# u of the low-rank term: loaded by rows and transposed on TensorE, or loaded transposed by single elements

## The chip, the cores and the metric

The kernel runs on the eight cores of one Trainium2 chip, with the same program on each and no traffic between them. The metric is the time of one execution in device microseconds, of the slowest core. Three runs of the kernel before gave a median of 89.06 us (88.94 to 89.14).

## The reference, cut to what matters

Four sequences of 1024 rows and 128 channels go through a layer norm, an attention of 16 heads of 8 channels each (keys, queries and values are the normed rows times a vector, or the rows themselves), a residual sum, a second layer norm and a feed-forward layer of 512 hidden channels.

```python
x = x + attention(layernorm(x))
h = bitlinear(n, w_fc) + gate * (n @ v.T @ fast_b.T @ u.T)   # n = layernorm(x)
r = max(h, 0)
x = x + bitlinear(r * r, w_proj)
```

`bitlinear` multiplies by a matrix that is rounded to -1, 0, 1 and scaled by row. u is 512 x 16 numbers of four bytes, fast_b is 16 x 16, v is 16 x 128. The low-rank term depends on weights alone, so the kernel adds the product gate * u * fast_b * v to the rounded w_fc once, before it multiplies any row with it.

## The kernel before, in words

Each core has half a sequence of queries (512 rows) and all 1024 rows as keys. The heads are taken in four groups of four. Group 0 runs first, straight from transposed rows; groups 1 to 3 need operands (KT and QT) that twelve copies from one place of the on-chip memory to another put in order.

The work of the attention is a pipeline. TensorE makes scores (line 513 for group 0, `score`, line 576, for the others), ScalarE takes their exponentials (line 447), and TensorE multiplies them with the values (`pv`, line 593). After group 0 comes a list of units, two banks of scores each. The loop of TensorE over them (lines 694 to 703) does this at every odd unit n: it waits until the exponentials of unit n are there, issues the scores of two units further ahead, does `other_work(n)`, and then the products of units n - 1 and n. So TensorE is a few units ahead of ScalarE at the scores, and other work that is put into the loop stands between scores and products.

`other_work` carries what the feed-forward layer needs of TensorE, at fixed unit numbers. `LOW_RANK_AT` (line 127) has the three steps of the low-rank product, at n = 3, 7 and 11: transpose u, multiply with fast_b, multiply with v. All three use one bank of the accumulator memory, and between them VectorE copies the bank out (`low_rank_factors`, lines 996 to 1003). Then `centre_weights` adds the product to w_fc, and at n = 17 and 25 TensorE transposes w_fc and w_proj.

All loads of weights are issued by SyncE, one after the other on one queue: rows of x, the two vectors rot and ent (128 numbers each, one per partition), fast_b, u, v, gate, w_fc, w_proj (lines 328 to 336). The second half of x is issued by ScalarE. After the loads the same SyncE queue issues the copies `move` (lines 338 to 351): it first waits until VectorE has split the keys (line 344), issues KT of pairs 0 to 2, waits for the queries (line 346), issues QT of pairs 0 and 1, and then the rest. The first scores of group 1 wait for the four copies of its pairs (line 571).

TensorE's first low-rank step waits for u and fast_b together (`s_fbu`, line 606), the second for v and gate.

Of the kernel before, what the change touches and what calls it, by code (L numbers as in the profile page):

```python
# [13 lines left out]
ALU = mybir.AluOpType  # L14
# [5 lines left out]
P = 128  # L20
# [29 lines left out]
HID, RANK = 512, 16  # L50
HC = HID // P
# [72 lines left out]


OUT_AT = [33, 41]
LOW_RANK_AT = [3, 7, 11]
W_AT = [17, 25]
FFN_T_AT = 43
FFN_H_AT = 45  # L130
# [3 lines left out]
def build(nc, x_in, rot, ent, fast_b, w_fc, w_proj, u_in, v_in, gate, out):  # L134
    with ExitStack() as ctx:
        def sb(name, shape, dt=F32):
            return ctx.enter_context(nc.sbuf_tensor(name, shape, dt))

        def sem(name):
            return ctx.enter_context(nc.semaphore(name))  # L140
# [3 lines left out]
        def bank(i):  # L144
            return psum[:, HALF * i:HALF * (i + 1)]

        o_bank, aux_ps = bank(7), bank(6)
# [58 lines left out]
        ident = sb("ident", [P, P])  # L206
# [10 lines left out]
        above, below = sb("w_above", [P, 2, HID]), sb("w_below", [P, 2, HID])  # L217

        ws, wh, wnh = (sb(n, [P, HC + 1]) for n in ("ws", "wh", "wnh"))
        u_sb = sb("u_sb", [P, HC, RANK])  # L220
        v_sb = sb("v_sb", [RANK, C])
        fb_sb = sb("fb_sb", [RANK, RANK])
        uT, ufbT = sb("uT", [RANK, HID]), sb("u_fast_b_transposed", [RANK, HID])
        gate_c = sb("gate_c", [RANK, 1])
# [13 lines left out]
        s_fbu = sem("s_fast_b_and_u_loaded")  # L238
        s_lw = sem("s_low_rank_weights_loaded")
# [24 lines left out]
        s_lt = sem("s_low_rank_product")  # L264
        s_lr = sem("s_low_rank_copied")
# [55 lines left out]
        def load_rows(engine, i):  # L321
            engine.dma_start(X[:, OT * i:OT * (i + 1), :],
                             x_in[OWN * i:OWN * (i + 1), :].rearrange("(p t) c -> p t c", p=P)).then_inc(s_x[i], 16)


        @block.sync
        def _(sp):
            load_rows(sp, 0)
            for column, src in ((rot_c, rot), (ent_c, ent)):
                sp.dma_start(column[:, :], src.rearrange("h (d o) -> (h d) o", o=1)).then_inc(s_wr, 16)  # L330
            sp.dma_start(fb_sb[:, :], fast_b).then_inc(s_fbu, 16)
            sp.dma_start(u_sb[:, :, :], u_in.rearrange("(t p) r -> p t r", p=P)).then_inc(s_fbu, 16)
            sp.dma_start(v_sb[:, :], v_in).then_inc(s_lw, 16)
            sp.dma_start(gate_c[:, :], gate.rearrange("(a b) -> a b", a=1).to_broadcast([RANK, 1])).then_inc(s_lw, 16)
            sp.dma_start(wfc[:, :, :], w_fc.rearrange("(t p) c -> p t c", p=P)).then_inc(s_w, 16)
            sp.dma_start(wpj[:, :], w_proj).then_inc(s_w, 16)

            def move(rows, places, pairs):
                for x in pairs:
                    c = D * HEADS[1 + x // GP][2 * (x % GP)]  # L340
                    sp.dma_start(rows[:, x, :], places[c:c + 2 * D, :, :]).then_inc(s_moved[x // GP], 16)

            sp.wait_ge(s_preset, 2)
            sp.wait_ge(s_ks, 1)
            move(KT, KS, range(0, GP + 1))
            sp.wait_ge(s_qs, 1)
            move(QT, QS, range(0, GP))
            move(KT, KS, range(GP + 1, 2 * GP))
            move(QT, QS, range(GP, 2 * GP))
            move(KT, KS, range(2 * GP, PAIRS))  # L350
            move(QT, QS, range(2 * GP, PAIRS))
            for i in range(QN):
                sp.wait_ge(s_y[i], 1)
                tiles = slice(QT_TILES * i, QT_TILES * (i + 1))
                sp.dma_start(out.rearrange("(p t) c -> p t c", p=P)[:, tiles, :], y[:, tiles, :]).then_inc(s_out[i], 16)
            for i in range(QN):
                sp.wait_ge(s_out[i], 16)
# [112 lines left out]
        def _(pe):  # L470
# [8 lines left out]
            def take_aux(reader):  # L479
                pe.wait_ge(*turn[0])  # L480
                turn[0] = reader
# [21 lines left out]
            for t in range(TILES):  # L503
                last = nc.tensor.matmul(sums_ps[:, H * t:H * (t + 1)], squares[:, P * t:P * (t + 1)], head_w[:, :],
                                        start=True, stop=True)
            last.then_inc(s_sums, 1)

            def score_quad(jt, queries):

                for h in range(HG):  # L510
                    at, _, _ = PLACES[0, jt, h]
                    rows = slice(QUAD_ROWS * h, QUAD_ROWS * (h + 1))
                    last = nc.tensor.matmul(bank(at), K0[rows, P * jt:P * (jt + 1)], queries[rows, :],  # L513
                                            start=True, stop=True, tile_position=(QUAD_ROWS * h, 0))
                return last
# [87 lines left out]
            def low_rank_step(i):  # L603
                take_aux((s_lr, 1 + i))
                if i == 0:
                    pe.wait_ge(s_fbu, 32)
                    for c in range(HC):
                        last = nc.tensor.transpose(aux_ps[0:RANK, P * c:P * (c + 1)], u_sb[:, c, :], ident[:, :])  # L608
                elif i == 1:
                    pe.wait_ge(s_lw, 32)  # L610
                    last = nc.tensor.matmul(aux_ps[0:RANK, :], fb_sb[:, :], uT[:, :], start=True, stop=True)  # L611
                else:
                    for c in range(HC):
                        last = nc.tensor.matmul(aux_ps[:, P * c:P * (c + 1)], ufbT[:, P * c:P * (c + 1)], v_sb[:, :],  # L614
                                                start=True, stop=True)
                last.then_inc(s_lt, 1)
# [21 lines left out]
            def project(f, t, c, ps):  # L638
                return nc.tensor.matmul(ps, relu2[:, f, c, P * t:P * (t + 1)], W2[:, c, :], start=c == 0, stop=c == HC - 1)  # L639
# [8 lines left out]
            def other_work(n):  # L648
                if n in LOW_RANK_AT:
                    low_rank_step(LOW_RANK_AT.index(n))  # L650
                if n in OUT_AT:
                    r = OUT_AT.index(n)
                    pe.wait_ge(s_ev, r + 1)
                    take_aux((s_att, r + 1))
                    transpose_output(r, aux_ps)
                if n in W_AT:
                    transpose_weights(W_AT.index(n))
                if n == FFN_T_AT:
                    take_aux((s_fTc, 1))
                    ffn_transpose(0, ffn_ps)  # L660
                if n == FFN_H_AT:
                    take_aux((s_relu, 1))
                    hidden_half(0, aux_ps)
# [51 lines left out]
            for c in range(HC // 2, HC):  # L715
                for t in range(QT_TILES):
                    last = project(0, t, c, late_p[t])
# [4 lines left out]
            for c in range(HC):  # L722
                pe.wait_ge(s_relu2, 1 + c + 1)
                for t in range(QT_TILES):
                    last = project(1, t, c, tail_p[t])
# [22 lines left out]
        def _(dve):  # L748
# [245 lines left out]


            def low_rank_factors():
                dve.wait_ge(s_lt, 1)
                nc.vector.tensor_copy(uT[:, :], aux_ps[0:RANK, :]).then_inc(s_lr, 1)  # L998
                dve.wait_ge(s_lw, 32)
                dve.wait_ge(s_lt, 2)  # L1000
                nc.vector.tensor_scalar(ufbT[:, :], aux_ps[0:RANK, :], gate_c[:, 0:1], None, ALU.mult).then_inc(s_lr, 1)
                dve.wait_ge(s_lt, 3)
                nc.vector.tensor_copy(low_rank[:, :, :].rearrange("p t c -> p (t c)"), aux_ps).then_inc(s_lr, 1)

            def centre_weights():
                dve.wait_ge(s_tern, 1)
                dve.wait_ge(s_lr, 3)
                wc = Chain(dve, c_centre)

                wc.link(nc.vector.tensor_tensor(out=wfc[:, :, :], in0=wfc[:, :, :], in1=low_rank[:, :, :], op=ALU.add))  # L1010
                wc.link(nc.vector.tensor_reduce(wsum[:, :], wfc[:, :, :], AX_X, ALU.add))
                nc.vector.scalar_tensor_tensor(out=wfc[:, :, :], in0=wsum[:, :].rearrange("p (t o) -> p t o", o=1).to_broadcast([P, HC, C]),
                                               scalar=-1.0 / C, in1=wfc[:, :, :], op0=ALU.mult, op1=ALU.add).then_inc(s_w1, 1)
# [25 lines left out]
            def last_output(t):  # L1039
                dve.wait_ge(s_fp, 2 + t)  # L1040
                rows = QT_TILES + t
                return nc.vector.scalar_tensor_tensor(out=y[:, rows, :], in0=tail_p[t], scalar=finv[:, rows:rows + 1],
                                                      in1=X[:, rows, :], op0=ALU.mult, op1=ALU.add)


            row_magnitudes()
            weight_masks()
            low_rank_factors()
            centre_weights()
            copy_weights(0)  # L1050
            copy_weights(1)
# [16 lines left out]
            for t in range(QT_TILES):  # L1068
                last = last_output(t)
# [30 lines left out]
```

## Time and profile before

| What | Value |
|---|---|
| median of three runs | 89.06 us (88.94 to 89.14) |
| the profiled execution: its own time | 89.05 us |
| the profiled execution: span of its slowest core, core 4 | 87.3 us |
| spans of the eight cores | 86.5 to 87.3 us |
| busy share of TensorE, ScalarE, VectorE, GpSimd | 89%, 81%, 48%, 27% |
| granted TensorE clock, all cores | 1.000 (2.4 GHz) |
| DMA packets of the core, of these under 512 B | 3898, 1184 |

The span runs from the first to the last instruction of the program on a core; the execution's own time is 1.75 us more. Engines: PE is TensorE, PEld its loads of weights, ACT ScalarE, DVE VectorE, POOL GpSimd, SP SyncE; "q" behind an engine's name is its instruction queue. A line number such as L608 is that of the kernel's code. In a view by time, the first number is the start in us from the start of the span and the second the duration; in brackets is how long the engine was idle before, and who released it.

### The profile page before, as it was taken

The numbers are of one execution on the slowest core, as the hardware profiler recorded it, in microseconds if no ns is written. First come the engines' busy times: TensorE is split into PE (matmuls) and PEld (weight loads), VectorE is DVE, ScalarE is ACT, GpSimd is POOL, SyncE is SP. The second block draws the span as 40 slices with busy tenths as digits, with TensorE's granted clock in tenths as the row PEclk, the third lists the DMA queues.
The fourth block names the chain that finished last, engine by engine and source line by source line (L and its number), as shares of the span: only waits on it lengthen the run. The fifth ranks groups of instructions, "written<-read, shape, count | busy, mean of one in ns | idle before, by whom it ended". The sixth has DMA issues, their size and how long they took to land.

```text
span 87.3 us, 1604 instructions; the slowest of 8 cores (86.5 to 87.3 us)
## 1 busy us (share of the span) xinstructions
PE 77.3 (89%) x631; PEld 27.9 (32%) x632; DVE 42.2 (48%) x123; ACT 71.0 (81%) x84; POOL 23.9 (27%) x40
## 2 busy tenths in 40 slices
PE   2995894999999878999999998899899989999970
PEld 1331332122222111211431311211354344668960
DVE  4268899999969700303075200030166045558460
ACT  4946705989999999998989999999999999707530
POOL 5919209990002999960000000000000000000030
PEclk9999999999999999999999999999999999999999
DMA  0766100001988989610000000000000000000003
GB/s 0 232 107 132 38 0 11 0 8 20 109 199 129 123 181 158 145 29 4 0 0 0 0 0 8 0 0 0 0 0 8 0 0 0 8 0 0 0 0 120
DMA packets 3898, 3.85 MB, mean 44 GB/s; under 512 B 1184, under 2 KB 2736, under 8 KB 3888
## 3 DMA queue, kind: packets, MB, share of 16 engines
q1 hardware_dynamic: 3744, 3.45, 21.3%
q10 hardware_dynamic: 144, 0.26, 0.8%
q8 instruction: 7, 0.11, 0.5%
q14 instruction: 3, 0.02, 0.1%
HBM read 1.09 MB, written 0.26 MB: 16 GB/s over the span
## 4 chain that ended last, share of the span: by engine, by line
PE 45%; ACT 40%; DMA 5%; DVE 4%; issue 2%; DVEq 0%; ACTq 0%
ACT E L447 37%; PE psum L593 17%; PE psum L513 9%; PE psum L576 5%; DMA X<-in_x 5%; PE psum L636 4%; PE psum L639 4%; ACT XN L435 2%; DVE bn L758 2%; PE psum L614 1%; PE psum L611 1%; PE psum L632 1%; DVE XT L838 1%; ACT squares L440 1%; PE psum L600 1%
## 5 line engine op out<-in xcount | busy, mean ns | idle before, releaser
L447 ACT ACTIVATE E<-psum 128x1024 f32<-128x1024 f32 (+2 forms) x64 | 57.9, 1033 | 1.7 <-PE psum L513 0.7
L593 PE MATMUL psum<-E,V 128*32 128x512 f32 (+1 forms) x320 | 33.9, 516 | 0.2 <-ACT E L447 0.2
L576 PE MATMUL psum<-QT,KT 64*128 64x512 bf16 (+1 forms) x128 | 14.7, 326 | 2.8 <-ACT E L447 2.8
L419 POOL TENSOR_TENSOR y<-projected,X 128x256 f32<-128x256 f32 x1 | 0.7, 726 | 45.1 <-ACT projected L465 45.1
L593 PEld LDWEIGHTS psum<-E,V 128*32 128x32 f32 x320 | 7.2, 108 | 15.0 <-issue 7.5
L576 PEld LDWEIGHTS psum<-QT,KT 64*128 64x128 bf16 x128 | 4.3, 94 | 21.6 <-ACT E L447 20.5
L513 PE MATMUL psum<-Q_with_shift,K 32*128 32x512 f32 x56 | 8.0, 639 | 0.4 <-ACT E L447 0.4
L474 PE MATMUL psum<-warm 128*128 128x512 bf16 x18 | 6.8, 530 | 1.6 <-DVE warm L750 1.5
L966 DVE COPY o_sb<-psum 128x256 f32<-128x256 f32 (+1 forms) x3 | 1.5, 514 | 9.0 <-PE psum L593 9.0
L1029 DVE COPY W<-psum 128x512 f32<-128x512 f32 x2 | 1.4, 692 | 9.2 <-PE psum L625 9.2
L414 POOL TENSOR_TENSOR w_above<-w_above,w_below 128x512 f32<-128x512 f32 x2 | 2.9, 1464 | 8.4 <-DVE w_below L958 8.4
L399 POOL COPY V<-XN 128x128 f32<-128x128 f32 (+1 forms) x6 | 4.1, 738 | 3.7 <-DVE shift_all L858 3.7
L447 ACT ACTIVATE E<-psum,shift_all 128x512 f32<-128x512 f32 (+1 forms) x2 | 2.1, 1112 | 3.1 <-PE psum L672 3.1
L639 PE MATMUL psum<-W,relu 128*128 128x128 f32 x32 | 4.2, 278 | 0.0
L636 PE MATMUL psum<-fT,W 128*128 128x256 f32 x16 | 4.2, 392 | 0.0
L513 PEld LDWEIGHTS psum<-Q_with_shift,K 32*128 32x128 f32 x56 | 2.2, 182 | 5.9 <-ACT E L447 5.0
L639 PEld LDWEIGHTS psum<-W,relu 128*128 128x128 f32 x32 | 3.9, 191 | 0.2
L474 PEld LDWEIGHTS psum<-warm 128*128 128x128 bf16 x19 | 2.3, 130 | 4.7 <-issue 3.0
L998 DVE COPY uT<-psum 16x512 f32<-16x512 f32 x1 | 0.7, 678 | 5.9 <-PE psum L608 5.9
L385 POOL TENSOR_TENSOR rstd<-var,neg_half 128x2 f32<-128x2 f32 x4 | 2.7, 702 | 2.1 <-DVE var L770 2.1
L435 ACT ACTIVATE XN<-X,neg_mean_over_deviation,rstd 128x128 f32<-128x128 f32 x4 | 1.6, 481 | 2.0 <-DVE neg_mean_over_deviation L775 2.0
L758 DVE BATCH_NORM_STATS2 bn<-X 128x6 f32<-128x128 f32 x8 | 2.0, 281 | 2.3 <-DMA X<-in_x 2.3
(122 smaller groups left out, 82.9 us busy)
## 6 DMA issues: line engine op xcount, KB each, us to landing
KT<-KS SPq DMA_DIRECT2D x6, 256.0 KB, 4.7
QT<-QS SPq DMA_DIRECT2D x6, 128.0 KB, 4.4
X<-in_x ACTq DMA_DIRECT2D x1, 256.0 KB, 4.4
X<-in_x SPq DMA_DIRECT2D x1, 256.0 KB, 4.3
w_fc<-in_L_ffn_w_fc SPq DMA_DIRECT2D x1, 256.0 KB, 4.0
w_proj<-in_L_ffn_w_proj SPq DMA_DIRECT2D x1, 256.0 KB, 5.4
out<-y SPq DMA_DIRECT2D x2, 128.0 KB, 1.7
u_sb<-in_L_ffn_u SPq DMA_DIRECT2D x1, 32.0 KB, 4.4
```

What stands on the lines that cost most here:

```text
L385: nc.gpsimd.tensor_tensor(out=rstd[:, tiles], in0=var[:, tiles], in1=neg_half[:, 0:STEP], op=ALU.pow).then_inc(s_rstd, 1)
L399: last = nc.gpsimd.tensor_copy(V[:, :, HG * g:HG * (g + 1), :][:, :, slots, at:at + D], channels)
L414: nc.gpsimd.tensor_tensor(out=o, in0=x, in1=z, op=op).then_inc(s_step, 1)
L435: nc.scalar.activation(XN[:, t, :], X[:, t, :], ACT.Identity, bias=nmr[:, t:t + 1], scale=rstd[:, t:t + 1]).then_inc(s_norm[0], 1)
L447: nc.scalar.activation(E[:, at:at + banks, :].rearrange("p k n -> p (k n)"), psum[:, HALF * first:HALF * (first + banks)], ACT.Exp, bias=s ...
L474: nc.tensor.matmul(ps, warm[:, 0:P], warm[:, :], start=True, stop=True)
L513: last = nc.tensor.matmul(bank(at), K0[rows, P * jt:P * (jt + 1)], queries[rows, :], start=True, stop=True, tile_position=(QUAD_ROWS * h, 0))
L576: last = nc.tensor.matmul(bank(unit_bank(n) + bk)[:, width * i:width * (i + 1)], KT[rows, x, P * jt:P * (jt + 1)], QT[rows, x, P * tiles[0 ...
L593: last = nc.tensor.matmul(o_bank[VW * h:VW * (h + 1), columns], V[:, jt, HG * g + h, :], E[:, at, width * i:width * (i + 1)], start=start, ...
L636: return nc.tensor.matmul(ps, W1[:, P * c:P * (c + 1)], fT[:, f, :], start=True, stop=True)
L639: return nc.tensor.matmul(ps, relu2[:, f, c, P * t:P * (t + 1)], W2[:, c, :], start=c == 0, stop=c == HC - 1)
L758: ch.then(nc.vector.bn_stats(bn[:, t, :], X[:, t, :]))
```

## The change

u is no longer loaded by rows into a tile of its own. One load, put behind w_proj on the same SyncE queue, reads it with rows and columns exchanged, straight into the transposed tile uT (16 partitions of 512 elements); neighbours in that tile are 64 bytes apart in the memory they come from. The four transposes on TensorE at n = 3 are gone, and so is VectorE's copy of their result. The remaining two steps of the low-rank product stay at n = 7 and n = 11. The semaphore that TensorE waits for counts fast_b and u as before.

```diff
-LOW_RANK_AT = [3, 7, 11]
+LOW_RANK_AT = [7, 11]
...
             sp.dma_start(fb_sb[:, :], fast_b).then_inc(s_fbu, 16)
-            sp.dma_start(u_sb[:, :, :], u_in.rearrange("(t p) r -> p t r", p=P)).then_inc(s_fbu, 16)
             sp.dma_start(v_sb[:, :], v_in).then_inc(s_lw, 16)
...
             sp.dma_start(wpj[:, :], w_proj).then_inc(s_w, 16)
+            sp.dma_start(uT[:, :], u_in.rearrange("h r -> r h"), allow_slow_non_contiguous=True).then_inc(s_fbu, 16)
...
                 if i == 0:
                     pe.wait_ge(s_fbu, 32)
-                    for c in range(HC):
-                        last = nc.tensor.transpose(aux_ps[0:RANK, P * c:P * (c + 1)], u_sb[:, c, :], ident[:, :])
-                elif i == 1:
-                    pe.wait_ge(s_lw, 32)
                     last = nc.tensor.matmul(aux_ps[0:RANK, :], fb_sb[:, :], uT[:, :], start=True, stop=True)
...
             def low_rank_factors():
+                dve.wait_ge(s_lw, 32)
                 dve.wait_ge(s_lt, 1)
-                nc.vector.tensor_copy(uT[:, :], aux_ps[0:RANK, :]).then_inc(s_lr, 1)
-                dve.wait_ge(s_lw, 32)
+                nc.vector.tensor_scalar(ufbT[:, :], aux_ps[0:RANK, :], gate_c[:, 0:1], None, ALU.mult).then_inc(s_lr, 1)
                 dve.wait_ge(s_lt, 2)
-                nc.vector.tensor_scalar(ufbT[:, :], aux_ps[0:RANK, :], gate_c[:, 0:1], None, ALU.mult).then_inc(s_lr, 1)
-                dve.wait_ge(s_lt, 3)
                 nc.vector.tensor_copy(low_rank[:, :, :].rearrange("p t c -> p (t c)"), aux_ps).then_inc(s_lr, 1)
...
-                dve.wait_ge(s_lr, 3)
+                dve.wait_ge(s_lr, 2)
```

## Rows read from the trace of the kernel before

**Rows 1.** The page: busy us by engine, and DMA engines' busy tenths in 40 slices.

```profile
PE 77.3 (89%) x631; PEld 27.9 (32%) x632; DVE 42.2 (48%) x123; ACT 71.0 (81%) x84; POOL 23.9 (27%) x40
...
DMA  0766100001988989610000000000000000000003
```

**Rows 2.** The chain of waits in time: start us, us, what.

```profile
29.07 5.62 ACT E L447 x6
...
35.34 0.54 PE psum L608 x4
...
45.47 24.88 ACT E L447 x27
```

**Rows 3.** The timeline of ACT, 27 to 52 us.

```profile
29.07 12.02 ACT L447 ACTIVATE E<-psum 128x512 f32<-128x512 f32 x13 [0.19 <-PE psum L513]
41.32 3.77 ACT L447 ACTIVATE E<-psum 128x1024 f32<-128x1024 f32 x4 [0.23 <-PE psum L576]
45.47 7.44 ACT L447 ACTIVATE E<-psum 128x1024 f32<-128x1024 f32 x8 [0.38 <-PE psum L576]
```

**Rows 4.** The timeline of PE, 27 to 52 us.

```profile
29.94 0.39 PE L576 MATMUL psum<-QT,KT 64*128 64x512 bf16 x2
...
32.90 0.60 PE L576 MATMUL psum<-QT,KT 64*128 64x512 bf16 x4 [0.23 <-ACT E L447]
...
34.73 0.60 PE L576 MATMUL psum<-QT,KT 64*128 64x512 bf16 x4 [0.23 <-ACT E L447]
35.27 0.60 PE L608 MATMUL psum<-ident,u_sb 128*16 128x128 f32 x4
...
36.80 0.60 PE L576 MATMUL psum<-QT,KT 64*128 64x512 bf16 x4
...
38.40 0.60 PE L576 MATMUL psum<-QT,KT 64*128 64x512 bf16 x4
38.94 1.03 PE L611 MATMUL psum<-uT,fb_sb 16*16 16x512 f32 x2
...
42.96 1.15 PE L614 MATMUL psum<-v_sb,u_fast_b_transposed 16*128 16x128 f32 x8
```

**Rows 5.** The timeline of DVE, 20 to 52 us.

```profile
35.91 0.68 DVE L998 COPY uT<-psum 16x512 f32<-16x512 f32 x1 [5.86 <-PE psum L608]
40.07 0.74 DVE L1001 TENSOR_SCALAR u_fast_b_transposed<-psum,gate_c 16x512 f32<-16x512 f32 x1 [3.48 <-PE psum L611]
```

**Rows 6.** The timeline of SP, 0 to 40 us: the issues of its queue.

```profile
2.65 0.42 SPq L332 DMA_DIRECT2D u_sb<-in_L_ffn_u  x1
...
4.59 1.43 SPq L336 DMA_DIRECT2D w_proj<-in_L_ffn_w_proj  x1
20.17 3.15 SPq L341 DMA_DIRECT2D KT<-KS  x3
23.82 3.10 SPq L341 DMA_DIRECT2D QT<-QS  x2
```

**Rows 7.** The DMA view, whole span: packets; an issue with KB and us to landing.

```profile
DMA packets 3898, 3.85 MB, mean 44 GB/s; under 512 B 1184, under 2 KB 2736, under 8 KB 3888
...
w_proj<-in_L_ffn_w_proj SPq DMA_DIRECT2D x1, 256.0 KB, 5.4
```

**Rows 8.** DMA, core 4, 5.5 to 5.7 us, SyncE's queue: packets, MB, share of 16 engines.

```profile
q1 hardware_dynamic: 360, 0.02, 127.9%
```

**Rows 9.** DMA, core 0, 4.0 to 4.2 us, SyncE's queue, columns as before.

```profile
q1 hardware_dynamic: 110, 0.00, 32.7%
```

**Rows 10.** DMA, core 4, 4.6 to 5.3 us, SyncE's queue, columns as before.

```profile
q1 hardware_dynamic: 130, 0.00, 8.7%
```

**Rows 11.** Stretches: busy us (PE, PEld, DVE, ACT, POOL), clock, DMA share, GB/s.

```profile
21.00:21.50 0.50, 0.50 (x8) 0.00 (x0) 0.50 (x1) 0.50 (x2) 0.00 (x0) 1.00 0.08 12
21.50:22.00 0.50, 0.50 (x8) 0.31 (x8) 0.47 (x2) 0.50 (x2) 0.00 (x0) 1.00 0.93 119
```

**Rows 12.** The waits: who waited for whom, us in total, times, longest us.

```profile
PEld psum L576 <- DMA QT<-QS: 0.8, 1, 0.8
```

More of the change, by code:

```diff
@@ L219, in build @@
         ws, wh, wnh = (sb(n, [P, HC + 1]) for n in ("ws", "wh", "wnh"))
-        u_sb = sb("u_sb", [P, HC, RANK])
         v_sb = sb("v_sb", [RANK, C])
```

## The prediction, made before the result was known

> **What bounds the kernel now.** I read the page first, then the chain of waits in order of time, then the timelines of ScalarE and TensorE around the change, then the DMA views.
>
> The page has TensorE busy for 77.3 us and ScalarE for 71.0 us of a span of 87.3 us [rows 1]. Neither number says which of them sets the end where the change lies. The chain does: from 29.07 us it runs through ScalarE's exponentials, leaves them for TensorE's work between 34.7 and 45.5 us, where the four transposes of u (L608) stand with 0.54 us, and comes back to the exponentials at 45.47 us, which it then follows for 24.88 us [rows 2]. So the removed transposes are on the chain as the view draws it. That view follows the last release back through work that stands back to back; it does not say that all of that work had to be where it is.
>
> The timeline of ScalarE says what a microsecond of TensorE is worth there. From 29.07 us thirteen exponentials run without a gap for 12.02 us. Then ScalarE waits for scores twice: 0.23 us before 41.32 and 0.38 us before 45.47 [rows 3]. These 0.61 us are all that a faster TensorE can give back in this stage; otherwise ScalarE is the bound of it.
>
> The third thing to see is the DMA. The engines are idle from about 11 to 20 us (slices 6 to 9 of 40, 2.18 us each, read 0) and busy from slice 11 to 17, when KT and QT are put in order [rows 1]. TensorE's first scores of group 1 wait 0.8 us for the last of these copies [rows 12]. So that series of copies runs close to the bound: the scores of the first unit stand at 29.94 for 0.39 us [rows 4], and whatever starts the copies later comes out at the scores.
>
> **TensorE's part: the transposes removed.** They take 0.54 us on the chain [rows 2], between the scores at 34.73 and the products. To see whether that reaches ScalarE I follow TensorE from one odd unit to the next. Where it is waiting for exponentials (0.23 us idle both times) its scores start at 32.90 and 34.73, so ScalarE's pace is 1.83 us for two units [rows 4]. At that pace the next two starts would be at 36.56 and 38.39. They were at 36.80 and 38.40, with no idle time before either [rows 4]. So the transposes made TensorE 0.24 us late at n = 5, and at n = 7 it is 0.01 us late, that is, on ScalarE's pace again. One round of scores and products takes 1.54 us (36.80 to 38.40 less its overlap, 0.54 + 1.00), against the 1.83 us of ScalarE; the spare 0.3 us of each round has paid the 0.54 us back before n = 7.
>
> Without the transposes TensorE would be ready at 34.73 + 1.54 = 36.27 and wait 0.29 us for the exponentials, start at 36.56, and at n = 7 start at 38.39 instead of 38.40. The gain at n = 7 is 0.01 us. From there the work is the same as before: fast_b's product at n = 7 (1.03 us) and v's at n = 11 (1.15 us) stay [rows 4], and the two waits of ScalarE, at 41.32 and 45.47, lie behind these two, not behind the transposes. While the transposes ran ScalarE had no gap. So the value is 0.01 us, taken as nothing. What hides it is ScalarE's own work, 0.92 us per exponential (12.02 / 13) [rows 3]; if the account is wrong, the gain cannot be over 0.54 us.
>
> **VectorE's part.** Its copy of uT took 0.68 us at 35.91 and then VectorE waited 3.48 us for the product with fast_b [rows 5]. The copy goes and the wait becomes longer; the multiplication by the gate stays at about 40.07, as its release (n = 7) doesn't move. VectorE's new first wait, for v and gate, is for loads of the first 10 us. Nothing else stands behind it in VectorE's order than steps of the same chain. Nothing, either side.
>
> **SyncE's part: u's load moves and changes its kind.** The old load left at 2.65 us; v, gate, w_fc and w_proj stood behind it [rows 6], and now come a little earlier. Nobody waits for them: VectorE first touches the weights after 24 us. Nothing.
>
> The new load is the ninth on SyncE's queue. It leaves after w_proj's issue ends, about 6.0 us (4.59 + 1.43), and its packets run behind w_proj's, which landed 5.4 us after issue, at 10.0 us [rows 6, 7]. It consists of 8192 single elements in 16 partitions. I take 16 engines with 512 elements each, as the 1184 packets under 512 B count so: 256 single elements of rot and ent, 512 rows of u, 16 of fast_b, 16 of gate, and 16 completions for each of the 24 transfers [rows 7].
>
> Behind it on that queue stand KT's copies. They are issued at 20.17 and the engines take them up at about 21.4 (share 0.08 in the half microsecond before 21.5, 0.93 in the one after) [rows 6, 11]. So u costs nothing if its last element is through by 21.4 us plus the slack of the first unit. That slack: unit 1's exponential ended just before 32.90, so unit 0's began about 2 x 0.92 us earlier, at 31.06, and its scores were done at 30.33 (29.94 + 0.39) [rows 3, 4], which leaves 0.7 us. The limit is 22.1 us, or (22.1 - 10.0) us / 512 = 23.6 ns per element on each engine.
>
> What one element costs no row shows for a long series; these bound it. From below: between 5.5 and 5.7 us core 4's queue took 360 packets, mostly u's rows of 64 B, or 16 x 200 / 360 = 8.9 ns per packet and engine [rows 8]. In the middle: on core 0, 110 packets in 0.2 us, nearly all single elements of rot and ent, or 29 ns each, as x was just ending [rows 9]. From above: on core 4, 130 packets in 0.7 us, 86 ns each; but the engines were busy with them for only 8.7%, 7.5 ns each [rows 10]. So 512 elements take 4.6, 14.8 or 44 us and are through at 14.6, 24.8 or 54 us, which costs 0, 2.7 or 32 us.
>
> I take the lowest, 4.6 us. It is the row of the same tensor with the same number of rows read. In the thin stretch of [rows 10] the engines stood idle between packets: each had only eight elements of a vector and then its completion, so what spaced them there is the ends of short transfers, and a series of 512 has one end.
>
> The Trainium skill speaks against this change: "DMA: Bandwidth & Descriptors", section "Rules for kernel authors", wants a transpose made by the hardware's DMA transpose and puts a plain copy with a rearranged pattern at 19 times its cost. By an estimate of mine, 19 times the 0.29 us that u's rows took at 8.9 ns each (32 per engine) would be 5.4 us, through at 15.4 us; so the rule would not change the sum, since the cover is longer than its price. No row before shows such a load.
>
> **The sum.** 0.01 us at n = 7, nothing on VectorE, nothing on SyncE while the load is through by 22.1 us: 89.05 us for the profiled execution (span 87.3 us and 1.75 us around it) stays 89.05, which is 0.01 us below the median of the three runs.
>
> **The rivals.**
>
> *B. The elements drain late and hold up KT and QT.* Place: the copies of L341, behind u on SyncE's queue. From 23.6 ns per element on, every further nanosecond costs 0.51 us, as the copies and everything behind them shift and ScalarE stands without scores of unit 0. At 29 ns it is 24.8 - 22.1 = 2.7 us: 91.75 us. For it: the only rows of single elements show 29 ns and more [rows 9, 10]. Against it: the busy time of 7.5 ns in them and the 8.9 ns of u's rows [rows 8, 10].
>
> The same page of the Trainium skill, section "Queues, rings and completion order", has each engine consume the descriptors of one issuing engine's ring in order; by it KT's packets can't pass u's, and without it B would cost less. No row before decides it.
>
> *C. The elements are as slow as the thin stretch.* At 86 ns u is through at 54 us and the cost is 32 us: 121 us. The wait for u at n = 7 (38.9 us) would then be late too, but the copies are later still. It needs the idle time of [rows 10] to be the price of each single element and not of the ends.
>
> *D. The transposes' place is worth something.* The chain names them [rows 2], and the two waits of ScalarE hold 0.61 us [rows 3]. If my pace of 1.83 us were off, up to 0.54 us come back: 88.5 us. Against it: TensorE's start at 38.40 fits ScalarE's pace to 0.01 us.
>
> *E. The change doesn't do what it says:* no; TensorE and VectorE lose these instructions whatever the load does.
>
> **How the numbers follow.** The forecast, no change, gets 0.60, with a range of its own from 88.9 to 89.2, about the spread of the three runs. B gets 0.22, C 0.09, D 0.09. A measurement of this kernel can tell about 0.2% from no change, 0.18 us. Faster is D without its smallest values: 0.08. Slower is B and C and a little of the forecast's own scatter: 0.32. The rest, 0.60, is the same. The predicted time is 89.05. The range of eight in ten goes down to 88.6, most of D, and up into B to 93.5 (31.8 ns per element), which leaves out C, the upper third of B and the best of D, some 0.18 in all.
>
> **What would show it.** Right: the first scores of group 1 stay near 29.9 us and KT's issues near 20.2; TensorE has a new idle time of about 0.3 us at n = 5, near 36.5; ScalarE's two waits of 0.23 and 0.38 us are still there; the load has 8192 packets more, over before 20 us. B or C: KT's issues or landings late, TensorE waiting for QT by more than 0.8 us, and ScalarE idle before unit 0 by as much as the kernel is longer. D: the waits at 41.32 and 45.47 shrink. Wrong altogether would be a longer time with KT and QT landing as before: then something else than the queue pays for the elements, such as the first 20 us of the program.

## The result, and the profile after

The changed kernel takes 93.78 us (median of four runs, 92.39 to 95.66) against 89.0 us for the kernel before on the same chip: 1.0384 times as long, with a 95% interval of 1.0327 to 1.0441. (The ratio compares the fast executions alone, 92.39 and 93.0 us; the other two, 94.57 and 95.66 us, lie more than 1.5% above the fastest, count as slow and stand in the median only.) The forecast was 89.05 us, and 93.78 us lies outside its range of 88.6 to 93.5 us.

The profiled execution took 93.0 us. The spans of its cores differ much more than before: 88.9, 88.5, 91.3, 89.2, 88.1, 87.3, 87.6 and 87.6 us for cores 0 to 7, against 86.5 to 87.3 us. Core 2 is the slowest, and the only one whose mean granted clock is below 1 (0.981).

The page (core 2), from top to bottom: busy us by engine; granted clock and DMA share in 40 slices of 2.28 us; packets; a DMA queue; a group of instructions.

```profile
PE 78.7 (86%) x628; PEld 27.9 (31%) x628; DVE 41.5 (45%) x122; ACT 71.0 (78%) x84; POOL 23.8 (26%) x40
...
PEclk9999999996599999999999999999999999999999
DMA  0767999005978897400000000000000000000003
DMA packets 11578, 3.85 MB, mean 42 GB/s; under 512 B 8864, under 2 KB 10416, under 8 KB 11568
...
q8 instruction: 7, 0.11, 0.7%
...
L512 PE MATMUL psum<-Q_with_shift,K 32*128 32x512 f32 x56 | 10.0, 710 | 1.7 <-issue 1.3
```

Against [rows 1] the slices 5 to 7 of the DMA row, once 1, 0, 0 at the end of the loads, now read 9, 9, 9. The packets under 512 B grew from 1184 [rows 7] by 7680: 8192 elements more, 512 rows of u less. Two slices of the clock show 6 and 5. And TensorE's scores of group 0 (L512, once L513) were idle for 1.3 us with "issue" as releaser: nothing that the profile knows held them. Queue q8, which I had not looked at before, carries 7 packets of 16 KB of a kind of its own, "instruction".

SyncE's timeline (start, us, what) and the load's line in the DMA view (KB, us from issue to landing), core 2:

```profile
4.60 1.42 SPq L335 DMA_DIRECT2D uT<-in_L_ffn_u  x1
20.19 3.12 SPq L340 DMA_DIRECT2D KT<-KS  x3
23.84 3.58 SPq L340 DMA_DIRECT2D QT<-QS  x2
...
uT<-in_L_ffn_u SPq DMA_DIRECT2D x1, 32.0 KB, 13.4
```

KT and QT leave when they did, at 20.19 and 23.84 us against 20.17 and 23.82 [rows 6], and u has landed at 18.0 us, before them. So the queue is not where the time went. The chain of waits of core 2 (start, us, what) has the place:

```profile
17.39 1.06 PE psum L512 x4
18.45 1.29 issue
19.74 1.13 PE psum L512 x4
20.87 1.33 PE psum L592 x8
22.20 2.02 PE psum L512 x8
24.22 1.29 PE psum L592 x8
25.51 1.07 PE psum L512 x8
26.59 1.00 PE psum L592 x8
```

In the middle of a group of eight matmuls TensorE stops at 18.45 us and goes on at 19.74 us. Core 3, whose clock stayed at full speed, shows the same without anything else. TensorE's timeline of core 3, after:

```profile
16.37 1.13 PE L512 MATMUL psum<-Q_with_shift,K 32*128 32x512 f32 x4
19.24 1.13 PE L512 MATMUL psum<-Q_with_shift,K 32*128 32x512 f32 x4 [1.75 <-issue]
20.30 1.06 PE L592 MATMUL psum<-E,V 128*32 128x512 f32 x8
```

The same of core 3, before:

```profile
16.34 1.23 PE L513 MATMUL psum<-Q_with_shift,K 32*128 32x512 f32 x8
17.50 1.06 PE L593 MATMUL psum<-E,V 128*32 128x512 f32 x8
```

From these scores to the products it was 1.16 us and is now 3.93 us: 2.77 us lost at one place, and the core's span grew by 2.7 us (86.5 to 89.2). On core 2 the stop costs 2.3 us in the same way (17.32 to 20.80 us in TensorE's timeline, less 1.16). Most of the rest of that core's 4.2 us (91.3 for 87.1) is the clock: the three groups from 20.87 us took 1.33, 2.02 and 1.29 us, and the same groups a little later 1.00, 1.07 and (again) 1.00, so 1.57 us more. Some 0.3 us stays unassigned. The stretches of core 2 (busy us of PE, PEld, DVE, ACT, POOL; clock; DMA share; GB/s):

```profile
21.00:22.00 1.00, 1.00 (x8) 0.00 (x0) 0.97 (x2) 1.00 (x2) 0.00 (x0) 0.70 0.46 59
22.00:23.00 1.00, 1.00 (x8) 0.52 (x8) 0.96 (x3) 0.85 (x1) 0.00 (x0) 0.50 0.95 109
...
25.00:26.00 1.00, 1.00 (x16) 0.31 (x8) 0.96 (x4) 1.00 (x2) 0.00 (x0) 1.00 0.80 186
```

A granted clock of 0.50 is the lower of the two levels, 1.2 GHz; the stretch with 0.70 has both levels in it. It came from 21 us on, after TensorE had stood still up to 19.74; on core 3, which had stood longer, it did not come in this execution.

What did TensorE wait for? The DMA view of core 3 by queue (packets, MB, share of 16 engines), before from 13 to 16 us, then after from 14 to 18.5 us:

```profile
q8 instruction: 1, 0.02, 2.9%
```

```profile
q1 hardware_dynamic: 486, 0.00, 26.4%
q8 instruction: 1, 0.02, 4.6%
```

A share times the stretch times 16 engines is the time of that one packet: 2.9% of 3 us, or 1.4 us, before, and 4.6% of 4.5 us, or 3.3 us, after, with the elements of u (q1) beside it. By the packets' own times it ran from 14.45 to 17.77 us, and TensorE went on at 19.24, 1.47 us later. On all eight cores the packet took 1.8 to 3.3 us (before 1.1 to 1.4), and the next matmul in TensorE's order came 1.30 to 1.48 us after its end. The packet is TensorE's next block of program, 256 instructions: from one later packet of q8 to the next, core 3 has 250 to 265 rows of TensorE in the trace. At about 13 us TensorE jumps over code for a general case that never runs with these inputs, and goes on at L667; counted in its order of instructions, that place lies 48 instructions before the end of a block (the trace has 49 rows of TensorE from L667 through the four scores that begin at 16.37 us). So they are used up where it stops. The packet also began later behind the jump, by 1.1 to 2.0 us on the eight cores against 1.0 to 1.3 before. And the stop is on every core: the four scores behind that place begin 0.4 to 2.9 us after the first of the eight, against 0.01 to 0.10 us before. Where the delay is short, the view has no gap, as TensorE is still at the scores ahead.

So theory F, as the expectations call it: the load of u slows the fetch of TensorE's next instruction block, and the stop that follows, with the clock behind it, is the whole cost. "Runtime: NRT & Kernel Launch" of the Trainium skill, section "Instruction fetch mechanics", describes 16 KiB blocks of 256 instructions, fetched by a DMA queue of the sequencer's own while the block before runs, and says that a taken branch out of what is held breaks this. The packets of q8 agree in size; here the fetch that came late was that of the block behind the branch's target.

### The profile page after: what moved, and what is told of

Read it like the earlier page. It is cut to its first block, busy times and chain, and to the rows that moved or that the text cites. A ratio compares the mean times of both kernels' runs of the same rounds, so it can differ in the third digit from the quotient of the medians.

```text
span 91.3 us, 1595 instructions; the slowest of 8 cores (87.3 to 91.3 us)
## 1 busy us (share of the span) xinstructions
PE 78.7 (86%) x628; PEld 27.9 (31%) x628; DVE 41.5 (45%) x122; ACT 71.0 (78%) x84; POOL 23.8 (26%) x40
## 4 chain that ended last, share of the span: by engine, by line
ACT 42%; PE 42%; DMA 5%; DVE 4%; issue 3%; DVEq 0%; ACTq 0%
ACT E L446 40%; PE psum L592 15%; PE psum L512 11%; DMA X<-in_x 5%; PE psum L631 4%; PE psum L575 4%; PE psum L634 4%; ACT XN L434 2%; DVE bn L753 2%; PE psum L609 1%; PE psum L606 1%; PE psum L627 1%; DVE XT L833 1%; ACT squares L439 1%; PE psum L599 1%
## 5 line engine op out<-in xcount | busy, mean ns | idle before, releaser
L592 PE MATMUL psum<-E,V 128*32 128x512 f32 (+1 forms) x320 | 34.6, 524 | 0.2 <-ACT E L446 0.2
L512 PE MATMUL psum<-Q_with_shift,K 32*128 32x512 f32 x56 | 10.0, 710 | 1.7 <-issue 1.3
L575 PEld LDWEIGHTS psum<-QT,KT 64*128 64x128 bf16 x128 | 4.3, 94 | 22.1 <-ACT E L446 20.9
L473 PE MATMUL psum<-warm 128*128 128x512 bf16 x19 | 6.1, 464 | 1.5 <-DVE warm L745 1.5
L994 DVE TENSOR_SCALAR u_fast_b_transposed<-psum,gate_c 16x512 f32<-16x512 f32 x1 | 0.7, 739 | 13.9 <-PE psum L606 13.9
L512 PEld LDWEIGHTS psum<-Q_with_shift,K 32*128 32x128 f32 x56 | 2.7, 200 | 8.6 <-ACT E L446 5.6
L493 PE MATMUL psum<-ident,XN 128*128 128x128 f32 x8 | 2.0, 315 | 1.9 <-ACT XN L434 1.7
```

Of the source, the lines that this page charges most:

```text
L473: nc.tensor.matmul(ps, warm[:, 0:P], warm[:, :], start=True, stop=True)
L493: last = nc.tensor.transpose(rows_ps[i][:, P * t:P * (t + 1)], XN[:, OT * i + t, :], ident[:, :])
L575: last = nc.tensor.matmul(bank(unit_bank(n) + bk)[:, width * i:width * (i + 1)], KT[rows, x, P * jt:P * (jt + 1)], QT[rows, x, P * tiles[0 ...
L592: last = nc.tensor.matmul(o_bank[VW * h:VW * (h + 1), columns], V[:, jt, HG * g + h, :], E[:, at, width * i:width * (i + 1)], start=start, ...
```

## The experiments

Times are medians, each beside the kernel before on the same chip; the ratio has its 95% interval.

**The same load as whole rows.**

```diff
-sp.dma_start(uT[:, :], u_in.rearrange("h r -> r h"), allow_slow_non_contiguous=True).then_inc(s_fbu, 16)
+sp.dma_start(uT[:, :], u_in.rearrange("(r a) c -> r (a c)", r=RANK)).then_inc(s_fbu, 16)
```

> The kernel after, but u comes as 16 whole rows of 512 neighbours instead of 8192 single elements, so rows and columns are not exchanged and the low-rank term is another one. Theory F (the single elements hold up the fetch of TensorE's instructions after its branch): without them the time is that of before, 88.9 to 89.2 us, and the idle time of TensorE in the third quad of scores (1.29 us on core 2 of after) is gone. This also tests the term of the sum that the removed transposes are worth 0.01 us: then not below 88.8. Rival R (the shorter program or the missing step at n = 3 is what costs): it stays at 92.4 to 93.8 us.

Measured: 89.35 us against 89.22, ratio 1.0013 [0.9974, 1.0052]. The packet of instructions takes 1.0 to 1.5 us on the eight cores and TensorE has no stop. Everything but the kind of the transfer is as in the changed kernel, so the whole loss is the elements'. This run also shows what the removal of the transposes is worth without them. ScalarE's timeline, core 4:

```profile
28.42 12.02 ACT L446 ACTIVATE E<-psum 128x512 f32<-128x512 f32 x13 [0.19 <-PE psum L512]
40.67 3.77 ACT L446 ACTIVATE E<-psum 128x1024 f32<-128x1024 f32 x4 [0.23 <-PE psum L575]
44.82 7.44 ACT L446 ACTIVATE E<-psum 128x1024 f32<-128x1024 f32 x8 [0.38 <-PE psum L575]
```

TensorE's timeline of the same stretch:

```profile
35.91 0.60 PE L575 MATMUL psum<-QT,KT 64*128 64x512 bf16 x4 [0.23 <-ACT E L446]
...
37.74 0.61 PE L575 MATMUL psum<-QT,KT 64*128 64x512 bf16 x4 [0.23 <-ACT E L446]
38.28 1.03 PE L606 MATMUL psum<-uT,fb_sb 16*16 16x512 f32 x2
```

The two waits of ScalarE are 0.23 and 0.38 us, to the digit those of [rows 3], and TensorE now idles 0.23 us at n = 5 and n = 7. All in this stage runs 0.65 us earlier than in [rows 3] (28.42 for 29.07), the exponentials and the product (38.28 for 38.94) alike, so the transposes gave back 0.01 us of it.

**The kernel before, with an element-wise load that nobody reads.**

```diff
...
 sp.dma_start(wpj[:, :], w_proj).then_inc(s_w, 16)
+sp.dma_start(unread[:, :], u_in.rearrange("h r -> r h"), allow_slow_non_contiguous=True).then_inc(s_unread, 16)
```

> The kernel before, unchanged in its computing, with one more load at the end of SyncE's loads: u by single elements into a tile that nobody reads. Theory F: the load alone makes the kernel as slow as after, 91.5 to 95 us, with the third quad of scores late. Rival R: the load is hidden, 88.9 to 89.3 us.

Measured: 96.16 us, ratio 1.0742 [1.0667, 1.0816]: the load alone does it, with TensorE's and VectorE's work as before, and more than expected. TensorE's timeline, core 3, and the packet of instructions from 17 to 20.3 us:

```profile
16.41 1.13 PE L517 MATMUL psum<-Q_with_shift,K 32*128 32x512 f32 x4
21.74 1.56 PE L517 MATMUL psum<-Q_with_shift,K 32*128 32x512 f32 x4 [4.20 <-issue]
```

```profile
q8 instruction: 1, 0.02, 6.0%
```

6.0% of 3.3 us and 16 engines is 3.2 us. The load has one more transfer ahead of it, its elements run to 15.0 to 17.8 us, and the fetch starts only at 15.1 to 17.1 us and ends at 17.8 to 20.2. Part of the 7.4% is the clock again: on core 3, the slowest, slices 10 to 13 of the granted clock (2.37 us each) read 7, 5, 5 and 8 behind the stop.

**The elements ahead of w_fc and w_proj.**

```diff
+sp.dma_start(uT[:, :], u_in.rearrange("h r -> r h"), allow_slow_non_contiguous=True).then_inc(s_fbu, 16)
 sp.dma_start(wfc[:, :, :], w_fc.rearrange("(t p) c -> p t c", p=P)).then_inc(s_w, 16)
 sp.dma_start(wpj[:, :], w_proj).then_inc(s_w, 16)
-sp.dma_start(uT[:, :], u_in.rearrange("h r -> r h"), allow_slow_non_contiguous=True).then_inc(s_fbu, 16)
```

> The kernel after with u's load two places earlier on the same queue, ahead of w_fc and w_proj. The same 8192 elements then run from about 5.5 to 12.5 us and are through before the fetch that follows the branch (14 to 15 us). Theory F: 88.9 to 89.4 us; w_fc and w_proj land some 6 us later, still ahead of their first use at 24 us. Rival K (single elements disturb the first 20 us wherever they run): 91 us or more.

Measured: 94.5 us (92.71 to 95.23) against 89.22; there is no ratio for this run. What F had been expected to give here did not come. TensorE's timeline, core 4, and two stretches of it:

```profile
18.66 1.86 PE L512 MATMUL psum<-Q_with_shift,K 32*128 32x512 f32 x4 [1.23 <-issue]
```

```profile
14.00:15.00 1.00, 1.00 (x8) 0.28 (x8) 1.00 (x1) 1.00 (x1) 1.00 (x1) 1.00 0.96 149
15.00:16.00 1.00, 0.80 (x12) 0.16 (x8) 0.93 (x3) 1.00 (x3) 1.00 (x2) 1.00 0.57 204
```

The elements are over by about 12 us, but now w_fc and w_proj, 149 and 204 GB/s in these stretches, run to 15.6 to 16.8 us. The packet of instructions is short again (1.1 to 1.3 us) but begins at 15.1 to 16.3 us instead of 13.5 to 14.6; on seven cores that is 1.9 to 3.7 us behind the jump, and on these seven the scores behind the place begin 0.5 to 2.4 us after the first of the eight. Core 4, the slowest, has a granted clock of 0.50 from 19 to 25 us as well. On core 3, whose jump came only at 14.4 us, the packet begins 1.1 us behind it and nothing stops, though loads run to 16.8 us. So F stands in a wider form: loads that still run when TensorE asks for its block can delay it, single elements or not; here the elements only push the others to that time.

**The code that is jumped over, 64 instructions shorter.** Two of group 0's four heads are left out in the general case, which doesn't run; the loads are those of the changed kernel.

```diff
-for h in range(HG):
+for h in range(HG // 2 if g == 0 else HG):
```

> The kernel after with the load as it is, but TensorE's branch that is never taken here (the general case) is 64 instructions shorter: two of four heads are left out of its first group. Nothing that runs is changed; behind the branch TensorE then has 112 instructions left instead of 48 before it needs the block that is fetched at 14 to 15 us. Theory F: it reaches that point some 3.5 us later, when the block is there, so 88.9 to 89.5 us, while the fetch still takes 2 to 3 us. Rival: if the elements slow TensorE in another way (its reads, the clock), it stays at 92.4 to 93.8 us.

Measured: 89.27 us against 89.22, ratio 1.001 [0.9967, 1.0053]. The DMA view, core 0, 15 to 19.5 us, and TensorE's timeline of that core:

```profile
q8 instruction: 1, 0.02, 4.6%
```

```profile
17.20 1.14 PE L512 MATMUL psum<-Q_with_shift,K 32*128 32x512 f32 x8
18.27 1.06 PE L592 MATMUL psum<-E,V 128*32 128x512 f32 x8
```

The fetch is as slow as ever (4.6% of 4.5 us, 3.3 us), and it costs nothing: TensorE has 112 instructions in hand behind the jump instead of 48, and its eight scores run through on every core. The packet after that one, which in the changed kernel starts at 18.3 to 20.9 us, starts at 22.7 to 24.3, so the end of the block has moved as the count says. This is the run that settles F: no load was touched, only the distance to the end of the block. It also settles another possibility: queue q14 carries a packet of 8 KB, of instructions too, which took 0.3 to 0.6 us at about 14 us before the change and 0.8 to 3.1 behind it. It takes 1.2 to 3.0 us here, and costs nothing.

**The kernel before, with the code that is jumped over 16 instructions longer.**

```diff
 pe.wait_ge(s_id16, 1)
+warm_up(8, aux_ps)
```

> The kernel before with 16 instructions added to TensorE's branch that is never taken; nothing that runs is changed and no load is added. Behind the branch TensorE has 32 instructions left instead of 48, so it needs the fetched block at about 16.4 us instead of 17.4, while by the trace of before the fetch ends at 15.7 us and TensorE could go on 1.4 us later, at 17.1. Theory F: TensorE waits 0.5 to 1 us there, 89.5 to 90.2 us (more where its clock falls). Rival: the block is there in good time before the change, and 89.0 us stays.

Measured: 90.05 us against 89.2, ratio 1.0101 [1.004, 1.0161], inside what F expected. TensorE's timeline of core 6, the slowest:

```profile
16.07 1.05 PE L594 MATMUL psum<-E,V 128*32 128x512 f32 x4 [0.20 <-ACT E L447]
17.33 1.05 PE L594 MATMUL psum<-E,V 128*32 128x512 f32 x4 [0.20 <-issue]
```

With 32 instructions in hand it stops after four of the products, and goes on 1.50 us after a packet that was not slow (14.79 to 15.83 us). All eight cores are late there, by 0.4 to 1.2 us. So the kernel before stood close to this stop. On core 4 its packet ended at 15.69 us, which by 1.30 to 1.50 us lets TensorE go on at 17.0 to 17.2; the scores behind its 48 instructions began at 17.36, right behind the first at 17.35, so the margin was 0.2 to 0.4 us. On core 3, whose packet ended at 14.89 us, there was none: those scores began at 16.44, 0.10 us behind the first, which is why the eight took 1.23 us there and 1.14 on core 4.

**Half of the elements.**

```diff
-sp.dma_start(uT[:, :], u_in.rearrange("h r -> r h"), allow_slow_non_contiguous=True).then_inc(s_fbu, 16)
+sp.dma_start(uT[:, 0:HID // 2], u_in[0:HID // 2, :].rearrange("h r -> r h"), allow_slow_non_contiguous=True).then_inc(s_fbu, 16)
+sp.dma_start(uT[:, HID // 2:HID], u_in[HID // 2:HID, :].rearrange("(r a) c -> r (a c)", r=RANK)).then_inc(s_fbu, 16)
...
-pe.wait_ge(s_fbu, 32)
+pe.wait_ge(s_fbu, 48)
```

> The kernel after with half the single elements: the first 256 columns of uT by 4096 elements, the other 256 as rows that are not exchanged, so half of the low-rank term is another one. The series ends near 11.5 us instead of 14.5 to 15. Theory F (what counts is whether loads still run when the block of instructions is fetched at 14 to 15 us): all of the cost is gone, 88.9 to 89.5 us, the fetch takes 0.9 to 1.4 us. Rival H (each element costs, wherever it runs): half of the cost stays, 91 to 91.5 us.

Measured: 89.31 us against 89.2, ratio 1.001 [0.9968, 1.0052]. Half the elements cost not half but nothing: they and all other loads are over by 12.3 us, ahead of the fetch, which takes 1.0 to 1.4 us.

**The load on ScalarE's queue, and there with the steps at n = 3 and 11.**

```diff
-sp.dma_start(uT[:, :], u_in.rearrange("h r -> r h"), allow_slow_non_contiguous=True).then_inc(s_fbu, 16)
...
 load_rows(act, 1)
+act.dma_start(uT[:, :], u_in.rearrange("h r -> r h"), allow_slow_non_contiguous=True).then_inc(s_fbu, 16)
...
-LOW_RANK_AT = [7, 11]
+LOW_RANK_AT = [3, 11]
```

The last two lines are in the second kernel alone.

> The kernel after with u's load on ScalarE's queue, right behind its half of x, so that the 8192 elements run beside the loads of SyncE's queue from about 4.7 us on instead of behind them. All loads together are through by 13 to 14 us. Theory F: 88.9 to 89.6 us, slower only as far as the last elements reach into the fetch on some core. Rival (the place in the queue doesn't matter, as it didn't when u was put ahead of w_fc): 92.5 to 94.5 us.

> As the run on ScalarE's queue, and the product with fast_b stands at n = 3, the place that the transposes left, instead of n = 7. ScalarE waits 0.23 us behind n = 7 and 0.38 us behind n = 11 in the kernel before, because both products follow each other within four rounds of 0.3 us spare time. With eight units between them the first wait should go and the second shrink: 0.2 to 0.5 us under the same kernel with [7, 11], 88.5 to 89.0 us. Rival (TensorE's order is paid back anyway): no difference.

Measured: 91.86 us against 89.2, ratio 1.0298 [1.0271, 1.0324], and 91.59 us, ratio 1.0296 [1.0251, 1.0341]. I had expected the early start to hide the load. It does not. The first reason is on VectorE's timeline of core 7, the slowest, second kernel, and in the granted clock of its 40 slices of 2.25 us:

```profile
9.49 0.16 DVE L781 SCALAR_TENSOR_TENSOR w_c<-rot_c,ent_c 128x1 f32<-128x1 f32 x1 [1.53 <-DMA ent_c<-n_L_attn_entangle_params]
```

```profile
PEclk9999965589999999999999999999999999999999
```

The load of ent, on SyncE's queue, now runs beside the elements. VectorE has it at 9.49 us instead of 7.70, and every core of this execution has it 0.8 to 2.2 us later; it is first in line there, so half of the normed rows and all that follows shift by as much. TensorE was busy for 1.16 of the 2 us from 8 us on (1.87 before), and its clock is at 0.50 from 12 to 18 us. Behind the jump this core has no stop, nor have the two slowest cores of the first kernel (1 and 4, 90.0 us), so there the loss is not the stop's. The second reason is on other cores; TensorE's timeline of core 3, first kernel, span 89.3 us:

```profile
19.33 1.13 PE L512 MATMUL psum<-Q_with_shift,K 32*128 32x512 f32 x4 [0.71 <-issue]
```

SyncE's loads run to 14.8 us there and u's elements to 16.7, the fetch goes from 16.08 to 17.85 us and TensorE stops as before. The steps at n = 3 and 11 change nothing. "DMA: Bandwidth & Descriptors" of the Trainium skill, section "Issuing engines are not separate DMA queues", says that transfers started by different engines run interleaved on the same 16 DMA engines; ent's wait agrees.

**The elements early, and w_fc and w_proj only after the first exponentials.** First with the steps at 7 and 11, then at 3 and 11.

```diff
+sp.dma_start(uT[:, :], u_in.rearrange("h r -> r h"), allow_slow_non_contiguous=True).then_inc(s_fbu, 16)
+sp.wait_ge(s_E, 1)
 sp.dma_start(wfc[:, :, :], w_fc.rearrange("(t p) c -> p t c", p=P)).then_inc(s_w, 16)
 sp.dma_start(wpj[:, :], w_proj).then_inc(s_w, 16)
-sp.dma_start(uT[:, :], u_in.rearrange("h r -> r h"), allow_slow_non_contiguous=True).then_inc(s_fbu, 16)
...
-LOW_RANK_AT = [7, 11]
+LOW_RANK_AT = [3, 11]
```

> The kernel after with u's single elements ahead of w_fc and w_proj, and these two issued only when the first exponential is done (about 16.2 us), that is, behind the fetch. The same 8192 elements, the same bytes; between about 12.5 us and 16.2 us no load runs. Theory F (any load that runs when the block is fetched at 14 to 15 us costs): 88.9 to 89.5 us, the fetch takes 0.9 to 1.4 us and TensorE has no idle time in the third quad of scores; w_fc and w_proj land near 20.5 us, before KT's copies. Rival K (single elements cost wherever they run, which putting them early left open): 91 us or more.

> As the run with w_fc and w_proj behind the fetch, and the product with fast_b at n = 3 instead of n = 7. If ScalarE's waits of 0.23 and 0.38 us come from the two products standing too close, the first goes and the second shrinks: 0.2 to 0.5 us less, 88.5 to 89.0 us, faster than both kernels. If TensorE's order is paid back anyway: the same as that run.

Measured: 89.55 us against 89.75, ratio 0.9974 [0.9928, 1.002], and 89.77 us, ratio 1.001 [0.9964, 1.0057]. All 8192 elements are loaded, and no loss is left in the ratio once the loads leave a gap at the fetch. The stretches of core 3, first kernel:

```profile
10.00:12.00 2.00, 1.68 (x19) 0.91 (x19) 1.82 (x9) 0.51 (x2) 0.00 (x0) 1.00 1.70 4
12.00:14.00 2.00, 1.18 (x11) 0.22 (x3) 1.97 (x6) 0.46 (x1) 1.68 (x4) 1.00 0.46 13
14.00:16.00 2.00, 1.43 (x12) 0.50 (x16) 1.93 (x3) 2.00 (x3) 2.00 (x3) 1.00 0.26 58
```

(Columns as above.) The DMA share falls from 1.70 to 0.26 by the time of the fetch. One thing was not as expected: the fetch takes 1.0 to 2.6 us on the eight cores and not 0.9 to 1.4. On core 0 it runs from 13.88 to 16.51 us, although the elements' packets end at 13.1, and the stop is still there, smaller; TensorE's timeline of that core, the slowest:

```profile
16.68 2.35 PE L513 MATMUL psum<-Q_with_shift,K 32*128 32x512 f32 x8
```

The eight scores take 2.35 us instead of 1.14. The second kernel says that an earlier fast_b product brings nothing: ScalarE's wait of 0.23 us stands behind n = 3 then.

**The kernel before, with its three steps at 1, 3 and 11.**

```diff
-LOW_RANK_AT = [3, 7, 11]
+LOW_RANK_AT = [1, 3, 11]
```

> The kernel before with its three low-rank steps at n = 1, 3 and 11 instead of 3, 7 and 11; loads and transposes as they were. If distance between the products is what ScalarE's two waits hang on: 88.5 to 88.9 us. If the transposes at n = 1 and the product at n = 3 now come too close (0.54 and 1.0 us against 0.3 us of spare time in a round), ScalarE waits about 0.3 us earlier instead, and 89.0 to 89.2 us stays.

Measured: 89.58 us against 89.75, ratio 1.0014 [0.9968, 1.0059]. ScalarE's waits become 0.46 us (the transposes stand one round ahead of that product) and 0.35 us: each whole product cost it a wait in every place tried.

**The kernel with the late w_fc and w_proj, and each product cut in two**, at n = 3, 5, 9 and 11.

```diff
-LOW_RANK_AT = [7, 11]
+LOW_RANK_AT = [3, 5, 9, 11]
...
-    last = nc.tensor.matmul(aux_ps[0:RANK, :], fb_sb[:, :], uT[:, :], start=True, stop=True)
+    last = nc.tensor.matmul(aux_ps[0:RANK, half], fb_sb[:, :], uT[:, half], start=True, stop=True)
...
-    for c in range(HC):
+    for c in range(HC)[HC // 2 * part:HC // 2 * (part + 1)]:
```

> As the run with w_fc and w_proj behind the fetch, but each of the two products is cut in two: fast_b's columns at n = 3 and 5, v's four matmuls at n = 9 and 11, about 0.5 us each instead of 1.0 and 1.1. The removed transposes (0.54 us at n = 3) cost ScalarE nothing, while each whole product cost it one wait (0.23 and 0.35 to 0.38 us) wherever it stood. If a step costs ScalarE only what it lasts beyond TensorE's lead of about 0.75 us, both waits go and the kernel is 0.6 us under that run, about 88.4 us beside a kernel before of 89.0. If the sum of the steps counts and not their size: the same as before.

Measured: 88.84 us against 89.16, ratio 0.9974 [0.9947, 1.0000]. ScalarE's timeline, core 4:

```profile
28.98 15.86 ACT L447 ACTIVATE E<-psum 128x512 f32<-128x512 f32 x17 [0.19 <-PE psum L513]
45.08 12.03 ACT L447 ACTIVATE E<-psum 128x1024 f32<-128x1024 f32 x13 [0.23 <-PE psum L576]
```

One wait of 0.23 us is left of 0.61, behind v's two halves, which take 0.71 us each in TensorE's timeline; I had expected both waits to go. The medians lie 0.3 us apart, about the 0.38 us that went, and the interval just reaches 1, so this is the best version here but not one that is clearly faster.

## Why the prediction was wrong, by its own steps

**The transposes: right.** A gain of 0.01 us, with ScalarE's two waits unchanged: in the changed kernel they read 0.23 and 0.38 us, as in [rows 3], and the run with whole rows shows TensorE's new idle time at n = 5 (0.23 us, forecast 0.29). Rival D falls with it. **VectorE's part: right.** The time is lost before 25 us, its steps come after 35 us, and no run contradicts the nothing.

**The time of the load: about right.** The forecast had the last element through at 14.6 us at 8.9 ns each, starting at 10.0 us. By the packets' own times the last begins at 13.8 to 15.5 us on the eight cores. Two sizes were off and cancelled: the middle eight tenths of the elements (410 of the 512 per engine) took 4.0 to 5.4 us, 10 to 13 ns each, but the series began at 7.4 to 8.8 us, as w_proj's last packets ended. The landing came at 15.8 to 18.3 us, inside the limit of 22.1, and KT and QT left on time. So rivals B and C did not happen; that B's 91.75 us comes near the measured time is chance. (A side sum was off too: by the prediction's own formula 93.5 us stands for 32.3 ns per element, not 31.8.)

**The cost of the load: the step that failed.** It is the sentence "So u costs nothing if its last element is through by 21.4 us plus the slack of the first unit", and the sum's "nothing on SyncE while the load is through by 22.1 us". It asked only who waits for u and what stands behind u on SyncE's queue. It left out who else uses the 16 DMA engines between 10 and 20 us, which it had read as idle [rows 1]. TensorE's sequencer does, at about 14 us, for one packet, and its work waits for that packet: 2.3 us on core 2 and 2.8 us on core 3, and on core 2 another 1.6 us go by the lower clock. The queue stood on the page, as "q8 instruction", among rows that I took for overhead.

The last sentence of the prediction named the case ("a longer time with KT and QT landing as before") and even the stretch, but gave it no mechanism, no price and no chance. The rule of the Trainium skill that it weighed, 19 times for a rearranged copy, gave 15.4 us for the end of the load, near the 13.8 to 15.5 us seen; the loss came not from that length but from what it met.

**What stays open.** The fetch is still slow on cores where the last element's packet is already recorded as over (on core 6 from 14.38 to 16.18 us, the last element at 13.81), while u's landing comes 2 us after it; core 0 of the run with the late w_fc is the same. No view shows what the DMA engines did in those 2 us. What in the DMA engine makes the packet start late beside the wide loads and take long beside the elements is not settled either, nor why the clock fell on core 2 and not on core 3.

## What to carry to other kernels

A load that nobody waits for need not be free: on the DMA engines it can meet an engine's own instruction block. Before calling a transfer hidden, find the instruction packets on the DMA view in its stretch, and idle time with "issue" as releaser in the middle of a run of equal instructions; behind a jump there may be little in hand, and a few instructions more or fewer in code that never runs can move the time by 1%. A gap in the loads at that moment, or a block boundary that lies further on, got it back here.

## What the runs showed of the hardware

- TensorE went on 1.30 to 1.48 us after its packet of instructions ended, on all eight cores of the changed kernel. The packet took 1.1 to 1.4 us in the kernel before and 1.8 to 3.3 us with the long series of single elements.
- The cost hangs on when the loads end, not on the number of elements: 4096 elements cost nothing, 8192 cost 3.8%, a transfer later 7.4%, and with a gap before the fetch nothing that the ratio shows (0.9974).
- Behind such a stop of 2.3 us core 2 lost another 1.57 us with its clock at the lower level.
- Steps of 0.60 us in TensorE's loop (the transposes, the halves of fast_b's product) cost ScalarE no wait, v's two halves of 0.71 us one of 0.23 us, and whole products of 1.03 to 1.15 us one of 0.23 to 0.46 us each, in every place tried.
